# The tail of a two-layer transformer kernel: the first pair of tiles ahead of the second, an earlier Exp, single last stores

**Profiler page.** The page is one execution under the profiler, slowest core; times in us unless marked ns, Lnnn a source line. Parts: engine busy times, 40 slices in busy tenths (PEclk is TensorE's granted clock), DMA queues, the critical chain, the costliest instruction groups (busy, mean ns, idle before and its releaser), DMA issues.

```text
span 1366.2 us, 22337 instructions
## 1 busy us (share of the span) xinstructions
PE 1308.7 (96%) x7987; PEld 1092.2 (80%) x7987; DVE 900.0 (66%) x1645; ACT 806.6 (59%) x1647; POOL 392.1 (29%) x324
## 2 busy tenths in 40 slices
PE   6899999999999888999999999999999999999996
PEld 5688888888888666788788787778888888888885
DVE  5889899898898868666766877776432232333345
ACT  4889898898988987656656666632211221213332
POOL 3121111211112117566766776510210120210000
PEclk9999999999999999999999999999999999999999
DMA  4110000000000113001201400200100010000001
GB/s 160 47 48 1 1 0 0 0 0 0 0 0 0 49 47 108 1 1 47 77 1 47 124 8 1 62 5 20 46 24 0 24 47 0 24 0 1 31 32 61
DMA packets 15495, 39.23 MB, mean 29 GB/s; under 512 B 2240, under 2 KB 2624, under 8 KB 14912
## 3 DMA queue, kind: packets, MB, share of 16 engines
q1 hardware_dynamic: 15424, 38.30, 8.5%
HBM read 34.10 MB, written 4.19 MB: 28 GB/s over the span
## 4 chain that ended last, share of the span: by engine, by line
PE 82%; DVE 9%; ACT 3%; issue 3%; POOL 2%; DMA 0%; DVEq 0%; POOLq 0%; ACTq 0%
PE PB L63 17%; PE PB L65 17%; PE PB L64 17%; PE PB L1550 6%; PE PB L1552 6%; PE PB L639 6%; PE PB L597 3%; PE PB L656 2%; PE PB L625 2%; PE PB L1421 1%; DVE tT L1194 1%; DVE X L1211 1%; PE PB L619 1%; PE PB L1510 1%; PE PB L667 1%
## 5 line engine op out<-in xcount | busy, mean ns | idle before, releaser
L1194 DVE SCALAR_TENSOR_TENSOR tT<-PB,tsgu,tT 128x512 f32<-128x512 f32 x224 | 157.7, 745 | 100.1 <-PE PB L1552 93.6
L925 POOL TENSOR_TENSOR tT<-tT 128x512 f32<-128x512 f32 x112 | 171.0, 1526 | 135.2 <-DVE tT L1194 135.2
L1014 ACT ACTIVATE tT<-PB,tsgu 128x512 f32<-128x512 f32 x224 | 141.8, 685 | 114.1 <-PE PB L1552 107.9
L397 ACT ACTIVATE taPR<-PB,anmx 128x128 f32<-128x128 f32 (+1 forms) x512 | 179.5, 440 | 30.5 <-DVE anmx L500 29.6
L1550 PE MATMUL PB<-tXTH,tQ 128*128 128x512 f32 x448 | 177.3, 396 | 9.9 <-DVE tT L1194 7.6
L1552 PE MATMUL PB<-tXTL,tQ 128*128 128x512 f32 x448 | 174.7, 390 | 0.0
L1385 DVE TENSOR_TENSOR tHF<-PB,tSG 128x512 f32<-128x512 f32 x40 | 27.7, 691 | 180.9 <-PE PB L65 180.9
L500 DVE TENSOR_REDUCE anmx<-PB 128x2 f32<-128x512 f32 (+1 forms) x192 | 129.9, 681 | 9.2 <-PE PB L625 5.7
L320 POOL TENSOR_TENSOR taRA<-taRA,taRB 128x512 f32<-128x512 f32 x31 | 39.8, 1283 | 326.7 <-DVE taRB L475 326.7
L63 PE MATMUL PB<-tXTH,tGUH 128*128 128x512 f32 x320 | 125.2, 391 | 0.0
L65 PE MATMUL PB<-tXTH,tGUL 128*128 128x512 f32 x320 | 124.6, 389 | 0.0
(11 more groups left out here) (182 smaller groups left out, 3221.2 us busy)
## 6 DMA issues: line engine op xcount, KB each, us to landing
tRGI<-in_gu SPq DMA_DIRECT2D x14, 512.0 KB, 4.3
tRG<-in_gu SPq DMA_DIRECT2D x10, 512.0 KB, 3.5
X<-in_x SPq DMA_DIRECT2D x8, 512.0 KB, 3.5
X<-in_wqkvo SPq DMA_DIRECT2D x4, 1024.0 KB, 6.4
out<-X SPq DMA_DIRECT2D x8, 512.0 KB, 2.8
tRDI<-in_d SPq DMA_DIRECT2D x14, 256.0 KB, 2.7
tSC<-in_sd SPq DMA_DIRECT2D x14, 256.0 KB, 3.9
tRD<-in_d SPq DMA_DIRECT2D x10, 256.0 KB, 3.2
```

The source lines that it names most:

```text
L397: ins = nc.scalar.activation(PR[:, j, h * w:(h + 1) * w], SC[j][:, h * w:(h + 1) * w], ACT.Exp, bias=nmx[:, j, h:h + 1])
L925: nc.gpsimd.tensor_tensor(t[:, 0, :], t[:, 0, :], t[:, 1, :], ALU.add).then_inc(self.s_sum, 1)
L1014: nc.scalar.activation(self.T[:, m % 4, p, :], PB[k][:, :], ACT.Identity, scale=self.sgu[:, c:c + 1]).then_inc(self.s_ta, 1)
L1194: nc.vector.scalar_tensor_tensor(t, PB[k][:, :], self.sgu[:, c:c + 1], t, ALU.mult, ALU.add).then_inc(self.s_tv, 1)
```

**Old kernel.**

| what | value |
|---|---|
| median of 3 runs | 1367.34 us |
| profiled execution, its own time | 1367.98 us |
| profiled execution, span | 1366.2 us |
| PE busy | 1308.7 us (96%) |
| DVE busy | 900.0 us (66%) |
| ACT busy | 806.6 us (59%) |
| stores out<-X | 8 of 512.0 KB, median 2.8 us from issue to landing |
| last down product ends (PE, L65) | 1339.79 us |
| last sum ends (DVE, L1296) | 1362.94 us |

**Reference program.**

```python
x = x + _L0_attn_ref(_layernorm(x), ...)
x = x + _L0_ffn_ref(_layernorm(x), ...)
x = x + _L1_attn_ref(_layernorm(x), ...)
x = x + _L1_ffn_ref(_layernorm(x), ...)

def _L1_ffn_ref(x, router_w, router_b, A, Bm):
    ...
    logits = flat @ router_w.T + router_b
    probs = jax.nn.softmax(logits, axis=-1)
    topv, topi = jax.lax.top_k(probs, TOP_K)
    gates = topv / jnp.sum(topv, axis=-1, keepdims=True)
    w = jnp.zeros((N, E), dtype=flat.dtype).at[jnp.arange(N)[:, None], topi].add(gates)
    h = jnp.einsum('nd,erd->ner', flat, A)
    hw = h * w[:, :, None]
    out = jnp.einsum('ner,eor->no', hw, Bm) * SCALING
```

**Modification.** On TensorE, ScalarE and VectorE the tail's list is reordered so that the first pair's turns, copies, rank products and gates stand ahead of the second pair's. The two pairs change places between banks 2 and 3 of PSUM for the rank products. VectorE's first split stands inside the second pair's gates. A one-column Exp, whose result nobody reads, is put ahead of the last turned of group 2. The last two tiles are stored singly, the others in pairs as before.

```diff
@@ sync
-        for j in range(0, NT, 2):
+        for j in range(0, NT - 2, 2):
             sp.wait_ge(self.s_y, j + 2)
             sp.dma_start(self.out[j:j + 2].rearrange("a p n -> p a n"), self.X[:, j:j + 2, :]).then_inc(self.s_st, 16)
-        sp.wait_ge(self.s_st, 16 * NT // 2)
+        for j in (NT - 2, NT - 1):
+            sp.wait_ge(self.s_y, j + 1)
+            sp.dma_start(self.out[j], self.X[:, j, :]).then_inc(self.s_st, 16)
+        sp.wait_ge(self.s_st, 16 * (NT // 2 + 1))
@@ scalar
+        nc.scalar.activation(self.warm[:, :], self.half[:, 0:1], ACT.Exp)
         turned(2, 3, 2, slice(0, D))
-        for t in range(4):
-            norm(11, t)
-        for t in range(4):
-            copy_turned(3, t, 4 + t)
-        for pair in range(2):
-            keep(3, pair, 2 + pair)
-            weigh(slice(2 * pair, 2 * pair + 2), 4 + pair)
-        for pair in range(2):
-            turned(3, 4 + pair, 4 + pair, slice(2 * pair * P, (2 * pair + 2) * P))
+        norm(11, 0)
+        norm(11, 1)
+        copy_turned(3, 0, 4)
+        copy_turned(3, 1, 5)
+        norm(11, 2)
+        norm(11, 3)
+        keep(3, 0, 3)
+        copy_turned(3, 2, 6)
+        copy_turned(3, 3, 7)
+        weigh(slice(0, 2), 4)
+        keep(3, 1, 2)
+        turned(3, 4, 4, slice(0, 2 * P))
+        weigh(slice(2, 4), 5)
+        turned(3, 5, 5, slice(2 * P, 4 * P))
@@ vector
-        def gates(e, tiles, pair):
+        def gates(e, tiles, pair, between=None):
...
+            if between:
+                between()
             dve.wait_ge(self.s_ex, e + 1 + (1 if e == 3 and pair == 1 else 0))
...
-        for pair in range(2):
-            gates(3, (2 * pair, 2 * pair + 1), pair)
-        for pair in range(2):
-            turned(3, 4 + pair, 4 + pair, slice(2 * pair * P, (2 * pair + 2) * P))
-        for t in range(4):
+        gates(3, (0, 1), 0)
+        gates(3, (2, 3), 1, lambda: turned(3, 4, 4, slice(0, 2 * P)))
+        result(3, 0, 6)
+        turned(3, 5, 5, slice(2 * P, 4 * P))
+        for t in range(1, 4):
             result(3, t, (6, 7, 0, 1)[t])
@@ tensor
-        for t in range(4):
-            pe.wait_ge(self.s_xa, 4 * 27 + t + 1)
-            turn(11, t, 4 + t)
+        for pair in range(2):
+            for t in (2 * pair, 2 * pair + 1):
+                pe.wait_ge(self.s_xa, 4 * 27 + t + 1)
+                turn(11, t, 4 + t)
+            pe.wait_ge(self.s_y, 9 + pair)
+            for t in (2 * pair, 2 * pair + 1):
+                hidden(3, t, 3 - pair)
+        weighed(3, (0, 1), 4, 4)
+        pe.wait_ge(self.s_htl, 4)
+        output(3, 0, 6)
+        output(3, 1, 7)
+        weighed(3, (2, 3), 5, 5)
+        pe.wait_ge(self.s_htl, 5)
         pe.wait_ge(self.s_y, 12)
-        for t in range(4):
-            hidden(3, t, 2 + t // 2)
-        for pair in range(2):
-            pe.wait_ge(self.s_xhi, 4 * 11 + 4)
-            weighed(3, (2 * pair, 2 * pair + 1), 4 + pair, 4 + pair)
-        for pair in range(2):
-            pe.wait_ge(self.s_htl, 4 + pair)
-            for t in (2 * pair, 2 * pair + 1):
-                output(3, t, (6, 7, 0, 1)[t])
+        output(3, 2, 0)
+        output(3, 3, 1)
```

More of the change, by code:

```diff
@@ L816, in __init__ @@
         self.point, self.disc, self.cdis = sb("point", [P, 1]), sb("disc", [P, G]), sb("cdis", [P, G])
-        self.half = sb("half", [P, 4])
+        self.half, self.warm = sb("half", [P, 4]), sb("warm", [P, 1])
         self.st, self.mv = sb("st", [P, 2, 4, 6]), sb("mv", [P, 2, 4, 2])
```

**Estimate beforehand.** The prediction took one chain from engine to engine in the last 25 us, with no engine full, to set the end. Gains of 3.5, 1 and half a microsecond sum to 5 us: 1362.4 us, range 1360.4 to 1364.8.

**Effect.** Change in run time: -0.45%.

| what | before | after |
|---|---|---|
| median | 1367.34 us (1366.20 to 1368.89, 5 runs) | 1361.84 us (1360.97 to 1362.40, 5 runs) |
| ratio after/before | | 0.9955, 95% interval 0.9944 to 0.9966 |
| profiled execution, own time | 1367.98 us | 1361.80 us |
| its span | 1366.2 us | 1360.0 us |
| first output of group 2 begins (PE) | 1339.62 us | 1339.08 us |

The kernel is faster by 5.5 us in the medians. The spans differ by 6.2 us, but 0.54 us of that lie ahead of the tail.

What follows compares the result with a forecast made beforehand.

Steps and rivals of the forecast that it cites:

- a sum of 5 us: Whole tail: 3.5 us to the last gate's end, 1 us behind it, half a microsecond for the single last store.
- The first pair's copies: ScalarE ahead of the second norms: two copies need 1.0 us of 1.42 idle; rank products start 3 us sooner, about 1344.9.
- The second pair's products: Tail's second pair: products through by about 1350, last gate's end at 1354 against 1357.55, 3.5 us won.
- Behind the last gate: Last gate to last sum: two outputs stand there now, so 5.4 us becomes 3.5 to 4.9, 1 us won.
- The single last store: End of the kernel: storing the last tiles singly was put at half a microsecond won.
- The loading of the exp table: ScalarE in the tail: 1.28 us on the chain moves to a wait of ScalarE; no gain of its own stated.
- The way to lose: TensorE stays at clock 0.53 throughout the tail: end about 1368, half a microsecond slower; chance of slower 0.02.
- The reason given: Why the slow clock was doubted: TensorE gets shorter gaps before this stretch than in the old kernel; no size.
- no engine is full in the tail: Last 25 us, behind the last down product: no engine full, one chain from engine to engine sets the end.

**Why the prediction was right.**

The forecast was 1362.4 us, by a sum of 5 us, and the kernel took 1361.84, 5.5 us less than before. The main cause of the gain is the new order of the engines' lists: by itself, without the early Exp and the single last stores, it shortened the tail (from the first output of group 2 to the end, 26.58 us before) by 4.29 of 5.66 us in the profiled executions. Its median shows less, a ratio of 0.9980 or 2.7 us (1.5 to 4.1), and its runs lie up to 5 us apart, the slower ones at a lower mean clock; with TensorE's gaps filled as well the tail is the same and the median ratio 0.9967, 4.5 us (2.9 to 6.2). Two thirds of the 4.29 us, 2.88 us, also came when the old order was kept and TensorE's gaps were filled with matmuls that nobody reads, so that its granted clock stayed at 1.00 instead of falling to 0.53 and 0.50. The order has the work itself in those gaps, and its clock stayed at 1.00 in all five traces. At equal clock, with the gaps filled in both orders, the new order is worth 23.70 - 22.31 = 1.39 us; what it would take at half clock was not measured. The early Exp adds 0.88 us (the whole change without it: 21.80 us of tail, with it 20.92), and the single last stores 0.49 us (without the early Exp the tail is 22.29 us with the last two tiles stored as a pair and 21.80 with single stores).

- The first pair's copies were to fit in ScalarE's idle 1.42 us ahead of the second norms, and its rank products to start at 1344.9 instead of 1347.9. They did: the copies took 1.29 us, and the products began at 1344.35 in a trace whose tail begins 0.54 us earlier, which is 1344.9 on the old scale. But the wait that ended last was one that the prediction does not name: VectorE's first sum of group 2, which frees the products' bank, ended at 1344.30, the first copy at 1344.06. The time was right partly by luck, as the two lie 0.24 us apart.
- The second pair's products were to be through by about 1350 and the last gate at 1354. Measured: 1349.76 and 1353.48, with the 0.54 us 1350.3 and 1354.0. The 3.5 us of this term came in full.
- Behind the last gate 5.4 us were to shrink to between 3.5 and 4.9. It was 3.8 us (1353.48 to 1357.28), near the lower bound, with the outputs at full clock. This term gave 1.6 us where 1 us was put in.
- The single last store was put at half a microsecond. From the last sum to the end of the span it was 3.26 us before and 2.72 after, 0.54 less, and 0.49 by the runs with and without it. The three terms come to 3.5 + 1.6 + 0.5 = 5.6 us, which is the 5.66 us by which the tail shrank.
- The loading of the exp table stood on the chain with 1.28 us, and was told as moved to a wait, without a term of its own. In the old order it was worth next to nothing: the early Exp alone shortened the tail by 0.13 us, and VectorE's stretch around the wait for it by 0.18, since VectorE's own preparation took nearly as long as the load. In the new order it is worth 0.88 us. A duration on the chain was not the price here in either order.
- The way to lose, a clock of 0.53 throughout that would end half a microsecond later than before, did not come: the clock stayed at 1.00 in each traced execution with the new order. Its price does not follow from its own figures: the second gate at 1357 is 0.55 us sooner than before, and even the longest 4.9 us behind it would put the last sum at 1361.9, 1 us before the old one. The reason given, that TensorE gets shorter gaps, is what the trace shows: it was busy for 3.81 of the 4.40 us from 1342.5, against 1.88 before.

What the prediction did not see is that holding the clock was half of what there was to win (2.88 of 5.66 us). It took the half clock of the old rows as a risk to the new order; the sum came out because those rows, with the slow matmuls in them, were what it subtracted from. Nor is it so that no engine is full in the tail: in the stretch of the rank products TensorE was busy for 3.52 of 3.60 us, at a clock of 0.53, and with the clock held they shrank from 5.12 to 3.94 us.

**What to carry to other kernels.**

In a tail where engines hand small pieces to each other, look at the granted clock by stretch before summing durations: interleaving the pieces pays twice, once by the earlier start and once by keeping TensorE busy enough to hold its clock, and a few added matmuls in the gaps of the old order tell the two apart. An item on the chain is worth only what the next engine would not have spent on its own work in the same time, and a reordering changes that: the same table load was worth 0.1 to 0.2 us in one order and 0.9 us in the other. When a change is small against the spread of the whole kernel, compare the length of the stage between two events of the trace.

**What the runs showed of the hardware.**

After the change, as before it, the end is set by the stores as much as by the last sum. The stretches of the kernel after, from the issue of its last stores:
```profile
1356.00:1357.00 1.00, 0.56 (x3) 0.13 (x1) 1.00 (x2) 0.00 (x0) 0.00 (x0) 1.00 0.63 240
1357.00:1358.00 1.00, 0.00 (x0) 0.00 (x0) 0.28 (x1) 0.00 (x0) 0.00 (x0) 1.00 1.02 377
1358.00:1359.00 1.00, 0.00 (x0) 0.00 (x0) 0.00 (x0) 0.00 (x0) 0.00 (x0) 1.00 1.02 385
1359.00:1360.00 1.00, 0.00 (x0) 0.00 (x0) 0.00 (x0) 0.00 (x0) 0.00 (x0) 1.00 0.13 47
```
The DMA engines are full for about 2.7 us without a break, at up to 385 GB/s, with the first pair's 512 KB and the two singles behind it; before the change they were full for about as long, from 1362.5 us on. The singles landed 2.3 us after their issue (median of two), the pairs 2.8. If the stores go on filling the DMA engines, a still earlier last sum alone would win little, and the first pair's store would have to go out sooner. This is argued and was not tried.
